# LSTM scan on Trainium2: the products of x for two steps in a PSUM bank of their own, copied by a mask into the accumulators

## What was changed

The products of x are summed for two steps at once. x is laid out in pairs of steps, so that 32 columns of weights are 16 sequences of two steps, and the high and the low part of x are weights of different matmuls: high x with `w_high`, low x with `w_high`, high x with `w_low`, each streaming 512 columns (both n), 48 matmuls per pair of steps into `x_acc`, a bank of its own for each of two pairs. A quarter of a pair (c = 0 to 3) is done at a time, half a pair behind each step, one pair ahead. ScalarE writes the bias into `x_acc` once per pair, for both accumulators at once, and a new `fill` copies `x_acc` into the accumulators of one step, scaled by a column that is 1 on the 16 rows of that step in each group of 32 and 0 on the others. The search for the scale of the next chunk begins two steps sooner and ends three steps sooner, and x is split behind the steps 11 to 15 of the chunk before. The layout of the accumulators changes to one tensor of two banks, and the indices of the recurrent matmuls, of the transposes and of the output's read of x change with the layouts.

```diff
-        x_halves = sb("x_halves", [128, CHUNK, C, 2, B], F16)
+        x_ring = [sb(f"x_ring{i}", [128, CHUNK // 2, 2 * F], F32) for i in range(2)]
+        x_halves = sb("x_halves", [128, CHUNK // 2, C, 2, 2 * B], F16)
...
-        acc = [[psum(f"acc{p}{n}", [128, 512], F32) for n in range(NG)] for p in range(2)]
-        wx_sums = psum("wx_sums", [128, 512], F32)
+        acc = [psum(f"acc{p}", [128, NG, 512], F32) for p in range(2)]
+        x_acc = [psum(f"x_acc{i}", [128, NG, GL], F32) for i in range(2)]
+        wx_sums = acc[1][:, 1, 0:4]
...
+            for parity in range(2):
+                pool.memset(step_mask[:, parity:parity + 1], parity).then_inc(mask_cleared, 1)
+            pool.wait_ge(mask_cleared, 2)
+            for j in range(Q):
+                for parity in range(2):
+                    pool.memset(step_mask[32 * j:32 * j + B, parity:parity + 1], 1 - parity).then_inc(mask_ready, 1)
+            pool.wait_ge(mask_ready, 2 * Q)
...
-            def place_bias(t):
-                for n in range(NG):
-                    act.activation(acc[t % 2][n][:, 0:GL], b_rows[:, n], ACT.Copy, scale=b_scale[t // CHUNK % 2])\
-                        .then_inc(bias_placed, 1)
+            def place_bias(pair):
+                act.activation(x_acc[pair % 2][:], b_rows[:], ACT.Copy, scale=b_scale[2 * pair // CHUNK % 2]).then_inc(bias_placed, 1)
+
+            def fill(t):
+                act.activation(acc[t % 2][:, :, 0:GL], x_acc[t // 2 % 2][:], ACT.Copy, scale=step_mask[:, t % 2:t % 2 + 1])\
+                    .then_inc(acc_filled, 1)
 
             act.wait_ge(b_ready, 1)
-            act.wait_ge(acc_opened, 2 * NG)
+            act.wait_ge(acc_opened, 2 * NG + 2)
             place_bias(0)
+            place_bias(1)
+            act.wait_ge(mask_ready, 2 * Q)
+            act.wait_ge(x_summed, 1)
+            fill(0)
 
             for t in range(T):
                 par = t % 2
                 chunk, at = divmod(t, CHUNK)
+                if t % 2 == 1 and t + 3 < T:
+                    act.wait_ge(acc_filled, t + 1)
+                    place_bias((t + 3) // 2)
                 if t + 1 < T:
-                    place_bias(t + 1)
+                    if t % 2 == 1:
+                        act.wait_ge(x_summed, (t + 1) // 2 + 1)
+                    fill(t + 1)
...
-                if at in (0, 1):
+                if chunk == 0 and at in (0, 1):
                     high_of_x(chunk, at + 2)
-                if at in (13, 14) and chunk + 1 < CHUNKS:
-                    if at == 13:
-                        act.wait_ge(x_loaded[(chunk + 1) % 2], 16 + 16 * QUARTERS * ((chunk + 1) // 2))
+                if at in (11, 12, 13, 14) and chunk + 1 < CHUNKS:
+                    if at == 11:
                         act.wait_ge(x_scale_ready, chunk + 2)
-                    high_of_x(chunk + 1, at - 13)
-                    if at == 14:
                         act.reg_load(rescale[(chunk + 1) % 2], inverses[(chunk + 1) % 2][0:1, 3:4])
                         act.reg_load(b_scale[(chunk + 1) % 2], scales[(chunk + 1) % 2][0:1, 3:4].bitcast(I32))
+                        act.wait_ge(x_loaded[(chunk + 1) % 2], 16 + 16 * QUARTERS * ((chunk + 1) // 2))
+                    high_of_x(chunk + 1, at - 11)
...
-            def input_part(slot, par, n):
-                for c in range(C):
-                    for w in (w_high["wx"], w_low["wx"]):
+            def input_part(pair, of):
+                for c in of:
+                    for half, w in ((0, w_high["wx"]), (1, w_high["wx"]), (0, w_low["wx"])):
                         for j in range(Q):
-                            pe.matmul(acc[par][n][32 * j:32 * j + 32, 0:GL], x_halves[:, slot, c], w[:, c, n * Q + j],
-                                      start=False, stop=False, skip_group_check=True)
+                            last = pe.matmul(x_acc[pair % 2][32 * j:32 * j + 32], x_halves[:, pair % (CHUNK // 2), c, half],
+                                             w[:, c].rearrange("p (n q) g -> p q n g", q=Q)[:, j],
+                                             start=False, stop=False, skip_group_check=True)
+                return last
...
+            for i in range(2):
+                for j in range(Q):
+                    opened = pe.matmul(x_acc[i][32 * j:32 * j + 32], h_halves[0][:, 0, 0:2],
+                                       w_high["wx"][:, 0].rearrange("p (n q) g -> p q n g", q=Q)[:, j],
+                                       start=True, stop=False, skip_group_check=True)
+                opened.then_inc(acc_opened, 1)
             pe.wait_ge(x_ready, 1)
-            for n in range(NG):
-                pe.wait_ge(bias_placed, n + 1)
-                input_part(0, 0, n)
+            pe.wait_ge(bias_placed, 1)
+            input_part(0, (0, 1, 2, 3)).then_inc(x_summed, 1)
+            pe.wait_ge(bias_placed, 2)
+            input_part(1, (0, 1))
+            pe.wait_ge(acc_filled, 1)
...
-                    if at + 1 == CHUNK:
-                        pe.wait_ge(x_ready, (t + 1) // QUARTER + 1)
-                    for n in range(NG):
-                        pe.wait_ge(bias_placed, NG * (t + 1) + n + 1)
-                        input_part((t + 1) % CHUNK, 1 - par, n)
-                if at == 8 and chunk + 1 < CHUNKS:
+                    pair = (t + 3) // 2
+                    if 2 * pair >= T:
+                        pe.wait_ge(acc_filled, t + 2)
+                    elif t % 2 == 1:
+                        if at == 13:
+                            pe.wait_ge(x_ready, QUARTERS * (chunk + 1) + 1)
+                        pe.wait_ge(bias_placed, pair + 1)
+                        input_part(pair, (0,))
+                        pe.wait_ge(acc_filled, t + 2)
+                        input_part(pair, (1,))
+                    else:
+                        input_part(pair, (2,))
+                        pe.wait_ge(acc_filled, t + 2)
+                        input_part(pair, (3,)).then_inc(x_summed, 1)
+                if at == 6 and chunk + 1 < CHUNKS:
...
-                dve.scalar_tensor_tensor(out_ring[half][:, slot, :], h_feat[par][:].rearrange("p c b -> p (c b)"),
-                                         inverses[following][:, 2:3].bitcast(F32), x_ring[chunk % 2][:, at, :],
-                                         ALU.mult, ALU.add).then_inc(out_ready, 1)
-
-                if at in (1, 2):
+                x_now = x_ring[chunk % 2][:, at // 2, :].rearrange("p (c s b) -> p c s b", s=2, b=B)[:, :, at % 2, :]
+                dve.scalar_tensor_tensor(out_ring[half][:, slot, :].rearrange("p (c b) -> p c b", b=B), h_feat[par][:],
+                                         inverses[following][:, 2:3].bitcast(F32), x_now, ALU.mult, ALU.add).then_inc(out_ready, 1)
+
+                if chunk == 0 and at in (1, 2):
                     low_of_x(chunk, at + 1)
                 if chunk + 1 == CHUNKS:
                     continue
-                if at in (3, 4, 5, 6):
-                    if at == 3:
+                if at in (1, 2, 3, 4):
+                    if at == 1:
                         dve.wait_ge(x_loaded[later], 16 + 16 * QUARTERS * ((chunk + 1) // 2))
-                    q = at - 3
-                    dve.tensor_reduce(x_tops[:, q:q + 1], x_ring[later][:, QUARTER * q:QUARTER * q + QUARTER, :], AX.XY, ALU.max,
+                    q = at - 1
+                    dve.tensor_reduce(x_tops[:, q:q + 1], x_ring[later][:, QUARTER // 2 * q:QUARTER // 2 * (q + 1), :], AX.XY, ALU.max,
                                       apply_absolute_value=True).then_inc(x_tops_done, 1)
-                elif at == 7:
+                elif at == 5:
                     dve.wait_ge(x_tops_done, QUARTERS * (chunk + 1))
                     dve.tensor_reduce(x_top[:], x_tops[:], AX.X, ALU.max).then_inc(x_top_ready, 1)
-                elif at == 9:
+                elif at == 7:
                     dve.wait_ge(x_sum_ready, chunk + 2)
                     x_bound_of()
-                elif at == 10:
+                elif at == 8:
                     dve.wait_ge(scale_step, 5 * chunk + 6)
                     x_exponent_of()
                     dve.wait_ge(scale_step, 5 * chunk + 7)
                     x_scale_of()
-                elif at == 11:
+                elif at == 9:
                     dve.wait_ge(scale_step, 5 * chunk + 8)
                     acc_scale_of()
-                elif at == 12:
                     dve.wait_ge(scale_step, 5 * chunk + 9)
                     scales_of(later)
-                elif at == 13:
+                elif at == 10:
                     dve.wait_ge(scale_step, 5 * chunk + 10)
                     inverses_of(later)
-                elif at in (14, 15):
-                    low_of_x(chunk + 1, at - 14)
+                elif at in (12, 13, 14, 15):
+                    low_of_x(chunk + 1, at - 12)
```

(52 more changed lines are left out.)

## The program it belongs to

```python
def reference(x, cond, Wx, Wh, b):          # x (16, 512, 512), cond (16, 512), Wx and Wh (512, 2048), b (2048,)
    xW = jnp.einsum('ntd,dg->ntg', x, Wx) + b
    def step(carry, xw_t):
        prev_h, prev_c = carry
        a = xw_t + prev_h @ Wh
        i = sigmoid(a[:, :H]); f = sigmoid(a[:, H:2*H]); o = sigmoid(a[:, 2*H:3*H]); g = tanh(a[:, 3*H:])
        next_c = f * prev_c + i * g
        next_h = o * jnp.tanh(next_c)
        return (next_h, next_c), next_h
    _, hs = jax.lax.scan(step, (cond, zeros), jnp.swapaxes(xW, 0, 1))
    return x + jnp.swapaxes(hs, 0, 1)
```

## Where the time went without the edit

| | |
|---|---|
| time, median of 3 runs | 1928.33 us (1927.99 to 1928.96) |
| the profiled execution, its own time | 1931.45 us |
| its span | 1929.7 us |
| busy share of PE, PEld, DVE, ACT | 97%, 84%, 94%, 51% |
| granted TensorE clock | 0.999 |
| x matmuls (L261), mean of one | 2 x 16384, 273 ns |
| recurrent matmuls (L267, L273), mean of one | 2 x 16384, 274 and 275 ns |
| bias into acc (L202, ScalarE, 128x256), mean of one | 1024, 369 ns |
| chain that ended last | PE 90%, DVE 7%, ACT 1%, DMA 1% |

### One profiled run, no edit

How to read it: one execution, slowest core, us unless ns; L and a number is a source line. 1 busy time by engine, 2 the same in 40 slices (tenths; PEclk the granted TensorE clock), 3 DMA queues, 4 the chain that set the end, 5 groups by cost and what they waited for, 6 DMA issues and landing times.

```text
span 1929.7 us, 145599 instructions
## 1 busy us (share of the span) xinstructions
PE 1878.0 (97%) x65588; PEld 1621.7 (84%) x65588; DVE 1819.2 (94%) x9739; ACT 991.1 (51%) x4241; POOL 2.6 (0%) x14
## 2 busy tenths in 40 slices
PE   1999999999999999999999999999999999999998
PEld 1888888888888888888888888888888888888887
DVE  8999999999999999999999999999999999999998
ACT  4455554555554555555555545555555555555554
POOL 0000000000000000000000000000000000000000
PEclk9999999999999999999999999999999999999999
DMA  5000000000000000000000000000000000000000
GB/s 202 15 27 21 22 27 21 21 24 24 21 22 27 21 21 27 22 21 21 27 21 22 27 21 21 23 25 21 22 27 21 21 24 24 22 21 27 18 13 15
DMA packets 39216, 51.56 MB, mean 27 GB/s; under 512 B 4416, under 2 KB 36160, under 8 KB 38592
## 3 DMA queue, kind: packets, MB, share of 16 engines
q1 hardware_dynamic: 37152, 37.77, 6.0%
q10 hardware_dynamic: 1440, 4.49, 0.6%
HBM read 25.46 MB, written 16.78 MB: 22 GB/s over the span
## 4 chain that ended last, share of the span: by engine, by line
PE 90%; DVE 7%; ACT 1%; DMA 1%; issue 0%; ACTq 0%; DVEq 0%
PE acc L261 44%; PE acc L267 23%; PE acc L273 23%; DVE turned L449 1%; DMA wh<-in_wh 1%; ACT x_halves L183 1%; DVE products L466 1%; DVE o_gate L471 0%; DVE preact L458 0%; DVE h_halves L491 0%; ACT acc L202 0%; DVE h_halves L482 0%; DVE wx_low L351 0%; DVE gates L476 0%; DVE wh_low L351 0%
## 5 line engine op out<-in xcount | busy, mean ns | idle before, releaser
L261 PE MATMUL acc<-wx_high,x_halves 128*32 128x256 f16 x16384 | 932.5, 273 | 5.2 <-ACT acc L202 1.8
L261 PE MATMUL acc<-wx_low,x_halves 128*32 128x256 f16 x16384 | 932.6, 273 | 0.6 <-issue 0.3
L273 PE MATMUL acc<-wh_high,h_halves 128*32 128x256 f16 x16384 | 724.7, 275 | 0.0
L267 PE MATMUL acc<-wh_low,h_halves 128*32 128x256 f16 x16384 | 720.9, 274 | 2.4 <-DVE wh_low L351 2.4
L216 ACT ACTIVATE gates<-preact 128x96 f32<-128x96 f32 x1024 | 289.3, 283 | 769.2 <-DVE preact L458 594.0
L449 DVE STREAM_TRANSPOSE turned<-acc 128x256 f32<-128x256 f32 x1024 | 457.0, 446 | 62.3 <-PE acc L273 56.3
L267 PEld LDWEIGHTS acc<-wh_low,h_halves 128*32 128x32 f16 x16384 | 389.8, 96 | 96.5 <-DVE h_halves L482 79.8
L261 PEld LDWEIGHTS acc<-wx_high,x_halves 128*32 128x32 f16 x16384 | 442.9, 97 | 24.8 <-ACT acc L202 11.4
L273 PEld LDWEIGHTS acc<-wh_high,h_halves 128*32 128x32 f16 x16384 | 354.7, 96 | 123.4
L261 PEld LDWEIGHTS acc<-wx_low,x_halves 128*32 128x32 f16 x16384 | 442.9, 97 | 12.3 <-issue 2.3
L202 ACT ACTIVATE acc<-b_rows 128x256 f32<-128x256 f32 x1024 | 345.3, 369 | 0.9 <-issue 0.3
(11 more groups left out here) (62 smaller groups left out, 390.3 us busy)
## 6 DMA issues: line engine op xcount, KB each, us to landing
out<-out_ring SPq DMA_DIRECT2D x128, 128.0 KB, 1.7
x_ring<-in_x SPq DMA_DIRECT2D x120, 128.0 KB, 2.2
wx<-in_wx ACTq DMA_DIRECT2D x4, 512.0 KB, 8.1
wx<-in_wx SPq DMA_DIRECT2D x4, 512.0 KB, 8.1
wh<-in_wh SPq DMA_DIRECT2D x4, 512.0 KB, 16.8
wh<-in_wh ACTq DMA_DIRECT2D x4, 512.0 KB, 17.2
x_ring<-in_x SPq DMA_DIRECT2D x2, 512.0 KB, 16.9
b_rows<-in_b ACTq DMA_DIRECT2D x1, 256.0 KB, 21.5
```

The lines of the kernel that those rows point to most:

```text
L261: pe.matmul(acc[par][n][32 * j:32 * j + 32, 0:GL], x_halves[:, slot, c], w[:, c, n * Q + j], start=False, stop=False, skip_group_check=True)
L267: pe.matmul(acc[par][n][32 * j:32 * j + 32, 0:GL], h_halves[1 - par][:, c, 0:2], w_low["wh"][:, c, n * Q + j], start=False, stop=False, sk ...
L273: last = pe.matmul(acc[par][n][32 * j:32 * j + 32, 0:GL], h_halves[1 - par][:, c, 1:3], w_high["wh"][:, c, n * Q + j], start=False, stop=c ...
```

## Expected

The prediction took the latency of VectorE and ScalarE in each step's closed loop as the bound, not x work; removing TensorE's late places once a chunk gave 1928.3 - 8 = 1920.5 us, range 1914 to 1932.

## Timing with the edit

The kernel needs nearly the same time, 0.32% less.

The changed kernel takes 1923.17 us (median of 9 runs, 1922.90 to 1923.49) against 1928.84 us for the kernel before beside it (median of 9 runs, 1927.99 to 1931.55). The ratio is 0.9968, 95% interval 0.9960 to 0.9976: 5.7 us faster, clear of noise. The profiled execution took 1922.97 us, its span is 1921.2 us.

A forecast was written before the change was run, and what follows sets the result against it.

The forecast's parts named there:

- The work on x is worth nothing in an ordinary step: Ordinary step on TensorE: x matmuls fall from 1.75 to 1.31 us, and the 0.44 us saved only lengthens the wait for h.
- The late bias at step 14: Once a chunk ScalarE waits 0.93 us for the inverses, so bias and x matmuls come late; the change removes this.
- The x_sums matmul in a full stretch: The matmul of x_sums sits where TensorE is full, once a chunk; summing x earlier removes the loss.
- The term of 8 us: Chunks take 58.62 us against 58.35 for 16 loops; the 0.27 us difference times 31 is 8 us, nearly all to go.
- ScalarE stays in time: 512-wide bias and fills, estimated 0.6 us each, should fit ScalarE's 1.29 us idle before the gates, even behind an x preparation.
- The way to the other side: Fills disturb PSUM transposes and matmuls, each loop grows 0.03 us, 15 us less the 8 gained: 1936 us; slower given 0.09.
- The clock: A fall of the clock through TensorE's new idle time, held unlikely; no size or separate chance given.

## Afterwards

### Why the prediction was right, and where it was not

A loop here is the time from one step's first transpose on VectorE to the next step's; loop lengths are medians over the chunks in the profiled execution. The prediction was 1920.5 us, 8 us faster, in a range of 1914 to 1932; the kernel took 1923.17 us against 1928.84, 5.7 us faster (ratio 0.9968, 0.9960 to 0.9976). The main cause of the outcome in these runs is that two places per chunk of 16 steps, where TensorE was late for h, are no longer late. The loop from step 14 fell from 3.777 to 3.646 us and the one with the x_sums matmul, from step 8, from 3.717 to 3.646, together 0.20 us times 31 chunks, 6.3 us. VectorE's denser schedule gives 1.2 us of that back at steps 9 and 10.

**The work on x is worth nothing in an ordinary step.** Right. Three quarters of the x columns and fewer busy TensorE microseconds (1695 against 1878) left ordinary loops at 3.646 us against 3.647. With only one of the three products of x left, TensorE waited 622 us for h instead of 182, and the ordinary loop was 3.650 us, as with four products on the same chip.

**The late bias at step 14.** Right. ScalarE waited 0.93 us for VectorE's inverses, then prepared x, then placed the bias, for which TensorE's x work waited 0.38 us, and the x matmuls ended after h was there (timeline of the kernel before):

```profile
1040.72 0.68 ACT L202 ACTIVATE acc<-b_rows 128x256 f32<-128x256 f32 x2
...
1041.14 0.10 PEld L261 LDWEIGHTS acc<-wx_high,x_halves 128*32 128x32 f16 x4 [0.38 <-ACT acc L202]
```

With the inverses computed one step sooner in the kernel before, and nothing else changed, this loop fell from 3.777 to 3.649 us, and the time by 0.27% (0.08 to 0.47%).

**The x_sums matmul in a full stretch.** Right in kind. With it left out of the kernel before as well, the loop from step 8 fell from 3.717 to 3.646 us; the time did not fall with it (1941.42 us against 1941.88), as loops at no fixed place held 6.7 us more in that execution. So this share is shown by the loop and not by the time. With the fourth product added to the changed kernel, so that TensorE had its old number of columns, 0.047 us of loss came back at its place, and 0.067 us where the x matmuls were also cut in half.

**The term of 8 us.** This is the step that was off. It took the distance of 30 chunks between the first and last x_sums matmul, 58.62 us each, less 16 ordinary loops, and called all of the 0.27 us the two late places. That mean also holds single loops of up to 4.02 us at no fixed place, 1.9 us in that execution; by the medians the fixed places hold 6.4 us. And "nearly all should go" left out what the moved work costs on VectorE: 0.04 us from step 9, where two dependent operations now stand behind one step (3.691 us), 1.2 us in all, and two loops of 3.97 us in the first chunk, 0.65 us once. Measured: 6.4 - 1.2 = 5.2 us at the fixed places, the rest of the 5.7 in the start and the ordinary loops, too small to divide. That the total came within 2.3 us of the 8 is in part luck: both times were taken where the late loops at no fixed place were few, and elsewhere the same change gave 14.6 us.

**ScalarE stays in time.** Right. The 512-wide bias and fill take 581 and 641 ns where 600 was estimated. ScalarE's idle time before the gates is 1.29 us in an ordinary step of the kernel before (first row), and behind an x preparation, a bias and a fill in the kernel after it still waits 0.41 us for VectorE there (the other rows, steps 14 to 15):

```profile
1001.06 0.28 ACT L216 ACTIVATE gates<-preact 128x96 f32<-128x96 f32 x1 [1.29 <-DVE preact L458]
...
1038.99 0.49 ACT L197 ACTIVATE x_halves<-x_ring,scales 128x256 f16<-128x256 f32 x1
1039.39 0.58 ACT L215 ACTIVATE x_acc<-b_rows 128x512 f32<-128x512 f32 x1
1039.91 0.64 ACT L218 ACTIVATE acc<-x_acc,step_mask 128x512 f32<-128x512 f32 x1
1040.95 0.28 ACT L241 ACTIVATE gates<-preact 128x96 f32<-128x96 f32 x1 [0.41 <-DVE preact L501]
```

**The way to the other side.** It was that the fills disturb matmuls and transposes in PSUM by 0.03 us a loop. Ordinary loops changed by 0.001 us. The clock, which the prediction held safe, was granted at 0.999 with 0.35 us more idle time of TensorE per step.

**What the prediction did not see.** The change also takes 31% of TensorE's instructions away, and in a later set of runs, on one chip, that was the larger part. There the kernel before took 1940.08 us, with loops of about 4 us in which TensorE pauses in the middle of equal matmuls, and the changed kernel took 1925.46 us: 14.6 us faster. By the profiled executions 5.2 us of that are the fixed places and 10.5 us late loops at no fixed place; 0.65 us is given back in the first chunk, and the remaining 0.4 us went in the start and in rounding. The evidence that it is the instructions: with the old number of columns in 98,424 instructions there was no such loop (1927.84 us where the kernel before took 1948.49), with the same columns in 131,192 instructions there were 14, and the time was that of the kernel before (ratio 0.9999, 0.9986 to 1.0012). The Trainium skill, "Runtime: NRT & Kernel Launch", section "Instruction fetch mechanics", says that an engine's instructions are refilled in blocks of 16 KiB, 256 instructions, while it runs. The traces agree: 512 fetches of 16 KB with 131,176 instructions, 352 with 90,232. The same section calls the cost of crossing from one block to the next mostly hidden. Here it was hidden in most loops, but 6 to 34 of 508 took 3.9 us or more where a loop of 3.65 us used up one block, so the measurement decides.

That the pause is a late fetch, and does not come from the weight loads, which were doubled with the matmuls, is borne out by its place in the traces. Six profiled executions had 256 instructions per loop. After their first three loops they have 316 gaps of more than 0.2 us between the starts of two matmuls of one program line, where 27 ns are usual. Count TensorE's instructions from the first one, waits for semaphores included: all 316 gaps stand ahead of instruction 194 or 195 of a block of 256. Without the waits, which load no weights, the place in the count wanders from 126 to 188, and in time it wanders from 0.8 to 2.4 us behind the loop's first transpose. Each gap ends 1.2 to 1.6 us after the end of a 16 KB fetch, and in none of 3047 blocks did that instruction start sooner than 1.18 us after one. All 101 loops of 3.9 us or more hold a gap of at least 0.19 us there. In the first set's profiled execution four of the six are loops of the x_sums matmul, where little room was left to absorb it.

What stays open: why the fetches cost more in some sets of runs and executions than in others was not tried. Ordinary loops of the changed kernel were 3.650 us in the later set and 3.646 in the first, 2.0 of the 2.3 us between its two times, without a known cause. The first loop of all took 3.65 us in some executions and 4.4 to 4.7 in others, and the run with one product spent 1.5 us more in its first three loops than that with four; that was not followed up.

### What to carry to other kernels

In a loop that is closed by a latency chain, an engine that looks 97% busy may be worth nothing: take the distance of the same instruction from loop to loop, by place in the period, and look for the few places that are longer. Use medians for what is bound to a place and means for what is not; a mean alone mixes two causes, as the 8 us did. When TensorE issues short matmuls back to back, count its instructions as well as its columns: late loops at no fixed place held 1.9 to 18.6 us in the six profiled executions with 256 instructions per loop and nothing in the four with 192 or fewer, where the time repeated within 0.7 us instead of 3.6 to 20. And when an engine pauses with nothing to wait for, count its instructions up to the pause: a place that is fixed in the count and not in the loop points to the fetch.

### What the hardware showed that was not expected

- With 256 TensorE instructions per loop of 3.65 us (matmuls of 256 columns, each with a weight load) there were pauses: 6 to 34 of 508 loops took 3.9 us or more, and 316 times 0.20 to 0.63 us passed between the starts of two equal matmuls that otherwise start 27 ns apart, each time at the same place of a block of 256 instructions and 1.2 to 1.6 us after a fetch. At 192 instructions per loop or fewer there was none in four profiled executions.
- The loss differs from execution to execution: the kernel before had medians of 1928.84, 1940.08 and 1948.49 us in three sets of runs, and on one chip it spread over 15 us, while the changed kernel spread over 0.6 us or less in two sets.
- ScalarE's copy of 128x512 float32 from PSUM to PSUM with a scale per partition took 641 ns, from SBUF to PSUM 581 ns, against 369 ns for 128x256 from SBUF.
